# Last attention stage of a decoder: score comparison and negation of the maxima move from VectorE to GpSimd, and the stage's order table changes

## The chip, the cores and the metric

The kernel runs on one core of one Trainium2 chip. The metric is the device time of one execution in microseconds (us), the median of several executions.

## The reference

A decoder of two layers on 32 sequences of 128 tokens with 128 channels. The change lies in the cross attention of the second layer, whose reference is, cut to what matters:

```python
def _L1_xattn_ref(query, key, value, Wq, bq, Wk, bk, Wv, bv, Wo, bo):
    NUM_HEADS = 16
    SPARSITY = 0.1
    ...
    rel = jnp.einsum('bhqd,bhkd->bhqk', q, k) * scale
    k_per_query = max(1, int(K * SPARSITY))          # 12 of 128
    top_rel = jax.lax.top_k(rel, k_per_query)[0]
    threshold = top_rel[..., -1:]
    attn = jnp.where(rel < threshold, -jnp.inf, rel)
    attn = jax.nn.softmax(attn, axis=-1)
    out = jnp.einsum('bhqk,bhkd->bhqd', attn, v)
    ...
x = x + _L1_xattn_ref(_layernorm(x, axis=-1), ctx_1024, ctx_1024, ...)
```

For each of 16 heads and each query, only the 12 largest of 128 scores keep a weight. The other stages (self attention and cross attention of layer 0, a mixture of 8 experts, self attention of layer 1, a routed mixture of 64 experts) stay as they are.

## The kernel before

The program runs stage after stage, with a barrier of all engines between them; the residual stream lies in SBUF (`xres`). The stage in question is `layer1_cross_attention`, where names begin with c1_ (c_ in the profile). It works on one sequence at a time, with four slots (`SL = 4`): every tile has four copies and each slot has two PSUM banks, so that four sequences are under way at once, one period apart.

The work of a sequence is cut into tasks, each on one engine. In their order, with the engine and the task's name:

- front: VectorE `norm` (`norm_stats`, L174 to L179), GpSimd `power` (L1465), VectorE `centre` (L1510), TensorE `turn` (L1647, L1648), ScalarE `turned` (L1581, L1583), TensorE `project` (L1653, L1654), ScalarE `high` (L1587, L1589), VectorE `low` (L1516, L1518), TensorE `spread` (16 matmuls, L1663), ScalarE `spread` (L1593, L1595), TensorE and ScalarE `value` (L1641, L1672, L1599)
- scores, in four groups g of four heads: TensorE `scores` (L1685), ScalarE `scores` (L1604: copy into `sc`)
- selection, for each group: VectorE `top8` (four MAX8, L1526), VectorE `rest` (L1532: the negated maxima `nmx`; L1535: four MATCH_REPLACE8 that blot out the eight found), ScalarE `exps` (four activations, L1611, with `nmx` as bias), VectorE `next8` (four MAX8 on what is left, L1543; the 12th largest is the threshold), VectorE `above` (L1550: 512 scores compared with the thresholds, 1 or 0 into `over`), GpSimd `keep` (L1472: `sc` = `over` times `ex`)
- end: TensorE `turn_weights` (four transposes, L1698), ScalarE `weights` (L1617), TensorE `weigh` (L1706), ScalarE `heads` (L1621), TensorE `turn_heads` (L1714), VectorE `divide` (L1557, L1559), TensorE `turn_out` (L1719), ScalarE `out_turned` (L1625), TensorE `project_out` (L1641, L1725), VectorE `add` (L1566)

The order of the tasks on each engine is not written by hand. `timetable` gets a list of tasks (engine, name, length in us, what they follow), a period of 19.0 us and a latency of 0.35 us; it lays them into a cyclic table, and may split a task there around others. `run` then emits on each engine all tasks of all four slots in the order of their starts in the table, unsplit, in a loop of seven turns with four sequences each, with the first turn's early tasks ahead of it and the last turn's late ones behind it. Each engine works strictly in that order and waits at each task for its semaphores. So the lengths in the list decide only the order. Of the waits around the change: `keep(g)` waits for `over` and `ex`; `exps(g)` waits for `nmx` and for `keep(g-1)`; `above(g)` waits for `next8(g)` and `keep(g-1)`; `centre` waits for `power`.

## Time and profile before

| | us |
|---|---|
| median of 3 executions | 2753.68 (2751.69 to 2754.26) |
| the profiled execution, its own time | 2757.23 |
| span in its profile | 2755.1 |
| first and last `power` of the stage (of 32), from the span's start | 1574.7 and 2136.1 |
| stage's last `add` | 2173.9 |

The span lies 2.1 us under the profiled execution's own time. Busy shares over the whole span: TensorE 72%, VectorE 60%, ScalarE 51%, GpSimd 22%; the stage in question takes some 600 us of the 2755. In timelines a row is the start in us, the duration in us, the engine, the line, the operation, output<-input, its shape and count, and in brackets the idle time just before it with what ended it.

### The profile page before, as it was taken

The numbers are of one execution on the slowest core, as the hardware profiler recorded it, in microseconds if no ns is written. First come the engines' busy times: TensorE is split into PE (matmuls) and PEld (weight loads), VectorE is DVE, ScalarE is ACT, GpSimd is POOL, SyncE is SP. The second block draws the span as 40 slices with busy tenths as digits, with TensorE's granted clock in tenths as the row PEclk, the third lists the DMA queues.
The fourth block names the chain that finished last, engine by engine and source line by source line (L and its number), as shares of the span: only waits on it lengthen the run. The fifth ranks groups of instructions, "written<-read, shape, count | busy, mean of one in ns | idle before, by whom it ended". The sixth has DMA issues, their size and how long they took to land. (4 is left out here: it accounts for less than half of the span.)

```text
span 2755.1 us, 51144 instructions
## 1 busy us (share of the span) xinstructions
PE 1995.3 (72%) x16620; PEld 1529.9 (56%) x16621; DVE 1644.8 (60%) x5771; ACT 1402.9 (51%) x3556; POOL 608.8 (22%) x696
## 2 busy tenths in 40 slices
PE   5899999768999969999999567777777530077300
PEld 4656656565677748888888545555555320067200
DVE  1444444444777746666666399999999781044222
ACT  2666666416899945554555266666666420034100
POOL 0000000010101001111111022322222377700376
PEclk8999999857999979999999765555555555588655
DMA  3000000040000000000000000000000131144322
GB/s 93 6 4 5 4 5 4 3 183 24 17 10 17 2 23 2 1 0 0 0 0 0 10 5 5 4 3 4 4 4 1 49 98 50 50 157 144 96 64 59
DMA packets 83523, 83.34 MB, mean 30 GB/s; under 512 B 19855, under 2 KB 64060, under 8 KB 81852
## 3 DMA queue, kind: packets, MB, share of 16 engines
q1 hardware_dynamic: 75196, 64.90, 7.5%
q0 software_dynamic: 8192, 16.79, 1.9%
q8 instruction: 66, 1.08, 0.2%
q14 instruction: 69, 0.57, 0.1%
HBM read 45.99 MB, written 35.67 MB: 30 GB/s over the span
## 5 line engine op out<-in xcount | busy, mean ns | idle before, releaser
L899 DVE TENSOR_TENSOR f_hidden_low<-f_hidden,f_hidden_high 128x512 f16<-128x512 f32 x256 | 184.3, 724 | 108.8 <-ACT f_hidden_high L1016 108.0
L1472 POOL TENSOR_TENSOR c_sc<-c_over,c_ex 128x512 f32<-128x512 bf16 x128 | 148.8, 1162 | 381.0 <-DVE c_over L1550 327.1
L1246 ACT ACTIVATE s_ex<-s_bank,s_nmx 128x128 f32<-128x128 f32 x512 | 145.9, 368 | 160.1 <-DVE s_nmx L1201 160.1
L1611 ACT ACTIVATE c_ex<-c_sc,c_nmx 128x128 f32<-128x128 f32 x512 | 163.5, 391 | 66.5 <-POOL c_sc L1472 49.1
L461 ACT ACTIVATE eh<-bank,nmx 128x128 f32<-128x128 f32 x512 | 146.2, 372 | 95.1 <-DVE nmx L398 95.0
L1012 ACT ACTIVATE f_hidden<-f_up,f_b 128x512 f32<-128x512 f32 x256 | 174.8, 683 | 20.9 <-PE f_up L969 20.7
L1140 POOL TENSOR_TENSOR s_rstd<-s_mom,s_neghalf 128x1 f32<-128x1 f32 x128 | 70.2, 549 | 489.4 <-DVE s_mom L179 489.4
L981 PE MATMUL f_down<-f_w_high,f_hidden_high 128*128 128x128 f16 x1024 | 174.8, 219 | 1.7 <-DVE f_hidden_low L899 1.7
L981 PE MATMUL f_down<-f_w_high,f_hidden_low 128*128 128x128 f16 x1024 | 174.8, 219 | 0.0
L981 PE MATMUL f_down<-f_w_low,f_hidden_high 128*128 128x128 f16 x1024 | 174.8, 219 | 0.0
L2189 PE MATMUL e_bank<-e_ident,e_xg 128*128 128x128 f32 x192 | 35.0, 321 | 187.5 <-DMA e_xg<-slots_in 187.5
L1902 POOL DMA_INDIRECT e_yg<-slots_out,e_address x128 | 122.1, 954 | 212.9 <-DMA slots_out<-e_yo 172.4
L398 DVE TENSOR_REDUCE nmx<-bank 128x4 f32<-128x512 f32 x128 | 88.5, 691 | 135.0 <-PE bank L551 134.9
L1016 ACT CAST f_hidden_high<-f_hidden 128x512 f16<-128x512 f32 x256 | 158.2, 618 | 8.1
L1698 PE MATMUL c_bank<-c_ident,c_sc 128*128 128x128 f32 x512 | 129.3, 403 | 31.2 <-POOL c_sc L1472 30.1
L1304 PE MATMUL s_bank<-s_kt,s_qt 64*128 64x128 f32 x1024 | 149.7, 287 | 0.0
L335 POOL TENSOR_TENSOR rstd<-mom,neghalf 128x1 f32<-128x1 f32 x64 | 35.2, 549 | 497.6 <-DVE mom L378 497.6
L1304 PEld LDWEIGHTS s_bank<-s_kt,s_qt 64*128 64x128 f32 x1024 | 125.0, 189 | 34.0 <-issue 34.0
L1893 POOL DMA_INDIRECT slots_in<-e_xn,e_address x128 | 127.0, 992 | 47.9 <-issue 41.5
L1535 DVE MATCH_REPLACE8 c_rest<-c_top,c_sc 128x128 f32<-128x128 f32 x512 | 135.0, 273 | 0.0
L2107 ACT CAST e_xh<-e_bank 128x512 f16<-128x512 f32 x48 | 27.4, 585 | 208.7 <-PE e_bank L2189 208.6
L2189 PEld LDWEIGHTS e_bank<-e_ident,e_xg 128*128 128x128 f32 x192 | 25.1, 166 | 189.8 <-DMA e_xg<-slots_in 188.8
(351 smaller groups left out, 5877.1 us busy)
## 6 DMA issues: line engine op xcount, KB each, us to landing
slots_in<-r_zeros SPq DMA_DIRECT2D x12, 1024.0 KB
e_xg<-slots_in SPq DMA_DIRECT2D x48, 256.0 KB, 2.8
slots_out<-e_yo SPq DMA_DIRECT2D x48, 256.0 KB, 2.3
f_w<-in_L_ffn_W SPq DMA_DIRECT2D x16, 256.0 KB, 2.9
e_staged<-in_L_ffn_keys SPq DMA_DIRECT2D x16, 256.0 KB, 3.1
e_staged<-in_L_ffn_values SPq DMA_DIRECT2D x16, 256.0 KB, 3.3
xres<-in_x SPq DMA_DIRECT2D x4, 512.0 KB, 6.0
cx<-in_ctx SPq DMA_DIRECT2D x32, 64.0 KB, 1.7
```

Of the source, the lines that this page charges most:

```text
L461: m = act.activation(eh[:, s, h * P:(h + 1) * P], bank[s][g % 2][:, h % HG * P:(h % HG + 1) * P], ACT.Exp, bias=nmx[:, s, h:h + 1])
L899: eng.tensor_tensor(hidden_parts[1][:, n % RING, c, :], hidden[:, n % RING, c, :], hidden_parts[0][:, n % RING, c, :], ALU.subtract).then_ ...
L981: m = pe.matmul(down[n % DOWN][:, k * P:(k + 1) * P], hidden_parts[x][:, n % RING, c, k * P:(k + 1) * P], w2_parts[w][:, n // GROUPS, c * ...
L1012: act.activation(hidden[:, n % RING, c, :], up[j % UP][:, :], func, bias=b1[:, s, c:c + 1] if b1_dram is not None else 0.0).then_inc(hidde ...
L1016: act.copy(hidden_parts[0][:, n % RING, c, :], hidden[:, n % RING, c, :]).then_inc(hidden_high, 1)
L1246: m = act.activation(ex[:, s, h * P:(h + 1) * P], bank[s][g % 2][:, h % HG * P:(h % HG + 1) * P], ACT.Exp, bias=nmx[:, s, h:h + 1])
L1304: m = pe.matmul(out[:, j * P:(j + 1) * P], qt[r, s, HG * (g % 2) + j, :], kt[r, s, :], start=False, stop=True, skip_group_check=True, tile ...
L1472: pool.tensor_tensor(sc[:, s, g * 512:(g + 1) * 512].rearrange("p (h k) -> p h k", h=HG), over[:, s, :, :], ex[:, s, :].rearrange("p (h k) ...
L1535: m = dve.match_replace(rest[:, s, h % HG, :], top[:, s, h, :], sc[:, s, h * P:(h + 1) * P], -3.0e38)
L1611: m = act.activation(ex[:, s, h % HG * P:(h % HG + 1) * P], sc[:, s, h * P:(h + 1) * P], ACT.Exp, bias=nmx[:, s, h:h + 1])
L1698: m = pe.transpose(bank[s][g % 2][:, j * P:(j + 1) * P], sc[:, s, h * P:(h + 1) * P], ident[:, :])
L1893: pool.indirect_dma_start(xs, bass.IndirectOffsetOnAxis(ap=address[:, q, k:k + 1], axis=0), xn[:, q, :], None).then_inc(scattered, 16)
```

## The change

GpSimd gets two new tasks for each group: `negate(g)` (the negated maxima, as a multiplication by a constant -1 tile) and `above(g)` (the comparison, now four instructions of 128x128 with the threshold as a per-partition scalar, in place of one of 128x512). VectorE loses the instruction that wrote `nmx` and the comparison. `exps(g)` now follows `negate(g)`. In the list of tasks the lengths of VectorE's `top8`, `rest` and `next8`, of ScalarE's `exps` and of GpSimd's `keep` change too, and with them the order on all engines.

```diff
--- before.py
+++ after.py
@@ -1384,11 +1384,11 @@
         top, next_ = sb("top", [P, SL, H, 8]), sb("next", [P, SL, H, 8])
         nmx = sb("nmx", [P, SL, H])
         ex, pt = sb("ex", [P, SL, HG * P]), sb("pt", [P, SL, H * P])
-        over = sb("over", [P, SL, HG, P], BF16)
+        over, minus = sb("over", [P, SL, HG, P], BF16), sb("minus", [P, 1])
         rcp, ao, aot = sb("rcp", [P, SL, H]), sb("ao", [P, SL, P]), sb("aot", [P, SL, P])
         bank = [[ctx.enter_context(nc.psum_tensor(f"c1_bank{s}{b}", [P, 512], F32)) for b in range(2)]
                 for s in range(SL)]
-        picks = sem("picks")
+        picks, pgate = sem("picks"), sem("pgate")
         w_in, consts_g, parts_ready, bias_in, vsteps, vgate, tgate = (
             sem("w_in"), sem("consts_g"), sem("parts"), sem("bias_in"), sem("vsteps"), sem("vgate"), sem("tgate"))
         ctx_in = Stage(nc, "c1", "ctx_in", SL)
@@ -1411,12 +1411,13 @@
              ("act", "value", 0.20, [("pe", "value")])] +
             score_tasks("scores", 0.5, "act", "scores", 0.5, [("act", "spread")], [("act", "value")]) +
             [task for g in range(NG) for task in (
-                ("dve", ("top8", g), 0.85, [("act", ("scores", g))]),
-                ("dve", ("rest", g), 0.95, [("dve", ("top8", g))] + ([("dve", ("next8", g - 1))] if g else [])),
-                ("act", ("exps", g), 1.15, [("dve", ("rest", g))] + ([("pool", ("keep", g - 1))] if g else [])),
-                ("dve", ("next8", g), 0.85, [("dve", ("rest", g))]),
-                ("dve", ("above", g), 0.75, [("dve", ("next8", g))] + ([("pool", ("keep", g - 1))] if g else [])),
-                ("pool", ("keep", g), 1.25, [("dve", ("above", g)), ("act", ("exps", g))]))] +
+                ("dve", ("top8", g), 1.10, [("act", ("scores", g))]),
+                ("pool", ("negate", g), 0.30, [("dve", ("top8", g))]),
+                ("dve", ("rest", g), 1.40, [("dve", ("top8", g))] + ([("dve", ("next8", g - 1))] if g else [])),
+                ("act", ("exps", g), 1.55, [("pool", ("negate", g))] + ([("pool", ("keep", g - 1))] if g else [])),
+                ("dve", ("next8", g), 1.10, [("dve", ("rest", g))]),
+                ("pool", ("above", g), 1.60, [("dve", ("next8", g))] + ([("pool", ("keep", g - 1))] if g else [])),
+                ("pool", ("keep", g), 1.20, [("pool", ("above", g)), ("act", ("exps", g))]))] +
             [task for g in range(NG) for task in (
                 ("pe", ("turn_weights", g), 0.85,
                  [("pool", ("keep", g)), ("act", ("scores", NG - 1))] + ([("act", ("weights", g - 2))] if g > 1 else [])),
@@ -1457,14 +1458,31 @@
             pool.memset(va[:, :, :, DH + 1:VW], 0.0).then_inc(consts_g, 1)
             pool.memset(va[:, :, :, DH:DH + 1], 1.0).then_inc(consts_g, 1)
             pool.memset(onesb[:, :], 1.0).then_inc(consts_g, 1)
-            pool.wait_ge(consts_g, 4)
-            open_stages(pool, t.rstd)
+            pool.memset(minus[:, :], -1.0).then_inc(consts_g, 1)
+            pool.wait_ge(consts_g, 5)
+            open_stages(pool, t.rstd, t.nmx, t.over, t.kept)
 
             def power(s, i):
                 pool.wait_ge(t.var.sem[s], t.var.at(i))
                 pool.tensor_tensor(rstd[:, s:s + 1], mom[:, s, 1:2], neghalf[:, :],
                                    ALU.pow).then_inc(t.rstd.sem[s], 1)
 
+            def negate(s, i, g):
+
+                pool.wait_ge(t.top8.sem[s], t.top8.at(i, g))
+                pool.tensor_tensor(nmx[:, s, g * HG:(g + 1) * HG], top[:, s, g * HG:(g + 1) * HG, 0],
+                                   minus[:, :].to_broadcast([P, HG]), ALU.mult).then_inc(t.nmx.sem[s], 1)
+
+            def above(s, i, g):
+
+                pool.wait_ge(t.next8.sem[s], t.next8.at(i, g))
+                pool.wait_ge(t.kept.sem[s], t.kept.at(i, g - 1))
+                pool.sem_inc(pgate, 1)
+                for h in range(g * HG, (g + 1) * HG):
+                    m = pool.tensor_scalar(over[:, s, h % HG, :], sc[:, s, h * P:(h + 1) * P],
+                                           next_[:, s, h, KEEP - 9:KEEP - 8], None, ALU.is_ge)
+                m.then_inc(t.over.sem[s], 1)
+
             def keep(s, i, g):
 
                 pool.wait_ge(t.over.sem[s], t.over.at(i, g))
@@ -1472,11 +1490,11 @@
                 pool.tensor_tensor(sc[:, s, g * 512:(g + 1) * 512].rearrange("p (h k) -> p h k", h=HG), over[:, s, :, :],
                                    ex[:, s, :].rearrange("p (h k) -> p h k", h=HG), ALU.mult).then_inc(t.kept.sem[s], 1)
 
-            run(pool, order["pool"], TURNS, {"power": power, "keep": keep})
+            run(pool, order["pool"], TURNS, {"power": power, "negate": negate, "above": above, "keep": keep})
 
         @block.vector
         def _(dve):
-            open_stages(dve, t.var, t.xn, t.low, t.top8, t.nmx, t.rest, t.next8, t.over, t.kept, t.ao)
+            open_stages(dve, t.var, t.xn, t.low, t.top8, t.rest, t.next8, t.ao)
             dve.wait_ge(w_in, 16 * 14)
 
             for part in COPIES:
@@ -1529,8 +1547,8 @@
             def rest_of_scores(s, i, g):
 
                 dve.wait_ge(t.top8.sem[s], t.top8.at(i, g))
-                dve.tensor_scalar(nmx[:, s, g * HG:(g + 1) * HG], top[:, s, g * HG:(g + 1) * HG, 0], -1.0, None,
-                                  ALU.mult).then_inc(t.nmx.sem[s], 1)
+                dve.wait_ge(t.next8.sem[s], t.next8.at(i, g - 1))
+                dve.sem_inc(vgate, 1)
                 for h in range(g * HG, (g + 1) * HG):
                     m = dve.match_replace(rest[:, s, h % HG, :], top[:, s, h, :], sc[:, s, h * P:(h + 1) * P], -3.0e38)
                 m.then_inc(t.rest.sem[s], 1)
@@ -1542,14 +1560,6 @@
                 for h in range(g * HG, (g + 1) * HG):
                     m = dve.max(next_[:, s, h, :], rest[:, s, h % HG, :])
                 m.then_inc(t.next8.sem[s], 1)
-
-            def above(s, i, g):
-
-                dve.wait_ge(t.next8.sem[s], t.next8.at(i, g))
-                dve.wait_ge(t.kept.sem[s], t.kept.at(i, g - 1))
-                dve.tensor_tensor(over[:, s, :, :], sc[:, s, g * 512:(g + 1) * 512].rearrange("p (h k) -> p h k", h=HG),
-                                  next_[:, s, g * HG:(g + 1) * HG, KEEP - 9:KEEP - 8].to_broadcast([P, HG, P]),
-                                  ALU.is_ge).then_inc(t.over.sem[s], 1)
 
             def divide(s, i):
                 dve.wait_ge(t.ot_ps.sem[s], t.ot_ps.at(i))
@@ -1567,7 +1577,7 @@
 
             run(dve, order["dve"], TURNS, {
                 "norm": norm, "centre": centre, "low": low, "top8": top8, "rest": rest_of_scores,
-                "next8": next8, "above": above, "divide": divide, "add": add}, steps, SL * 3)
+                "next8": next8, "divide": divide, "add": add}, steps, SL * 3)
 
         @block.scalar
         def _(act):
```

In the loop, GpSimd's order for one sequence before (`power`, then four `keep`):

```order
L1465 TENSOR_TENSOR c_rstd<-c_mom,c_neghalf 128x1
L1472 TENSOR_TENSOR c_sc<-c_over,c_ex 128x512 x4
L1465 TENSOR_TENSOR c_rstd<-c_mom,c_neghalf 128x1
L1472 TENSOR_TENSOR c_sc<-c_over,c_ex 128x512 x4
L1465 TENSOR_TENSOR c_rstd<-c_mom,c_neghalf 128x1
```

And after the change, from one `power` (L1467) over one period to the next; L1482 is `above`, L1473 `negate`, L1490 `keep`:

```order
L1467 TENSOR_TENSOR c_rstd<-c_mom,c_neghalf 128x1
L1482 TENSOR_SCALAR c_over<-c_sc,c_next 128x128 x4
L1473 TENSOR_TENSOR c_nmx<-c_top,c_minus 128x4
L1490 TENSOR_TENSOR c_sc<-c_over,c_ex 128x512
L1482 TENSOR_SCALAR c_over<-c_sc,c_next 128x128 x4
L1473 TENSOR_TENSOR c_nmx<-c_top,c_minus 128x4
L1490 TENSOR_TENSOR c_sc<-c_over,c_ex 128x512
L1482 TENSOR_SCALAR c_over<-c_sc,c_next 128x128 x4
L1473 TENSOR_TENSOR c_nmx<-c_top,c_minus 128x4
L1490 TENSOR_TENSOR c_sc<-c_over,c_ex 128x512
L1482 TENSOR_SCALAR c_over<-c_sc,c_next 128x128 x4
L1473 TENSOR_TENSOR c_nmx<-c_top,c_minus 128x4
```

By the table these are `power`, `above(1)`, `negate(2)`, `keep(1)`, `above(2)`, `negate(3)`, `keep(2)`, `above(3)`, `negate(0)` of the next sequence, and (below the last row) `keep(3)`, `above(0)`, `negate(1)`, `keep(0)` and the next `power`. `power` of the next sequence stands between `keep(0)` and `keep(1)` of this one in both; now `above(0)` and `negate(1)` stand ahead of that `keep(0)`.

TensorE's order in the front of sequence 2 (banks 20 and 21), before, from `turn` to the first of the 16 matmuls of `spread`:

```order
L1647 MATMUL c1_bank21<-c1_ident,c1_cx 128x128
L1648 MATMUL c1_bank20<-c1_ident,c1_xn 128x128
L1653 MATMUL c1_bank21<-c1_xt,c1_wq 128x128
L1654 MATMUL c1_bank20<-c1_ct,c1_wk 128x128
L1714 MATMUL c1_bank00<-c1_ident,c1_ot 128x128 x4
L1698 MATMUL c1_bank11<-c1_ident,c1_sc 128x128 x4
L1663 MATMUL c1_bank21<-c1_qh,c1_pick_qh 128x128
```

And the same stretch after the change (L1657 and L1658 are `turn`, L1708 `turn_weights`, L1663 and L1664 `project`, L1716 `weigh`, L1673 `spread`):

```order
L1657 MATMUL c1_bank21<-c1_ident,c1_cx 128x128
L1658 MATMUL c1_bank20<-c1_ident,c1_xn 128x128
L1708 MATMUL c1_bank10<-c1_ident,c1_sc 128x128 x4
L1708 MATMUL c1_bank01<-c1_ident,c1_sc 128x128 x4
L1663 MATMUL c1_bank21<-c1_xt,c1_wq 128x128
L1664 MATMUL c1_bank20<-c1_ct,c1_wk 128x128
L1716 MATMUL c1_bank01<-c1_pt,c1_va 32x128 x4
L1708 MATMUL c1_bank11<-c1_ident,c1_sc 128x128 x4
L1673 MATMUL c1_bank21<-c1_qh,c1_pick_qh 128x128
```

Two `turn_weights` (group 0 of the sequence before, group 3 of the one before that) now stand between `turn` and `project`, and `weigh(0)` and `turn_weights(1)` between `project` and `spread`. On ScalarE, `high` now stands ahead of `exps(2)` with `weights(3)` between them, and `exps(3)` stands between `value` and `scores(0)`, where before it stood ahead of `value`. On VectorE, `centre` follows `top8(2)` at once, where before `next8(1)` stood between them.

## Rows read from the trace of the kernel before

**Rows 1.** The page's second part: busy tenths in 40 slices of 68.9 us.
```profile
DVE  1444444444777746666666399999999781044222
...
PEclk8999999857999979999999765555555555588655
```

**Rows 2.** Windows: busy time of each engine in 100 us inside the stage.
```profile
1800.00:1900.00 100.00, 72.70 (x526) 50.48 (x525) 92.55 (x441) 66.11 (x179) 28.12 (x28) 0.59 0.01 4
```

**Rows 3.** Source line of `power`: durations in ns, first and last start.
```profile
L1465 POOL TENSOR_TENSOR c_rstd<-c_mom,c_neghalf x32: 548/548/551, 1574.7 to 2136.1; 128x1 f32<-128x1 f32 x32
```

**Rows 4.** Groups of instructions: busy us, mean ns | idle before, releasers.
```profile
L1611 ACT ACTIVATE c_ex<-c_sc,c_nmx 128x128 f32<-128x128 f32 x512 | 163.5, 391 | 66.5 <-POOL c_sc L1472 49.1 <-DVE c_nmx L1532 17.5
L1472 POOL TENSOR_TENSOR c_sc<-c_over,c_ex 128x512 f32<-128x512 bf16 x128 | 148.8, 1162 | 381.0 <-DVE c_over L1550 327.1 <-ACT c_ex L1611 53.9
...
L1550 DVE TENSOR_TENSOR c_over<-c_sc,c_next 128x512 bf16<-128x512 f32 x128 | 88.0, 688 | 2.9
...
L1532 DVE TENSOR_SCALAR c_nmx<-c_top 128x4 f32<-128x4 f32 x128 | 55.9, 437 | 1.1
```

**Rows 5.** Timelines of GpSimd and VectorE at one `keep`.
```profile
1858.55 1.17 POOL L1472 TENSOR_TENSOR c_sc<-c_over,c_ex 128x512 f32<-128x512 bf16 x1 [4.23 <-DVE c_over L1550]
...
1858.59 1.16 DVE L1532 TENSOR_SCALAR c_nmx<-c_top 128x4 f32<-128x4 f32 x1
```

**Rows 6.** Timeline of VectorE over one lap of the stage's ring.
```profile
1835.11 0.87 DVE L1526 MAX8 c_top<-c_sc 128x8 f32<-128x128 f32 x4 [0.42 <-ACT c_sc L1604]
...
1837.93 0.85 DVE L1543 MAX8 c_next<-c_rest 128x8 f32<-128x128 f32 x4
...
1841.73 0.28 DVE L174 BATCH_NORM_STATS2 c_stat<-xres 128x6 f32 x1
...
1842.37 0.15 DVE L179 TENSOR_SCALAR c_mom<-c_mom 128x1 f32<-128x1 f32 x1
...
1854.09 0.87 DVE L1526 MAX8 c_top<-c_sc 128x8 f32<-128x128 f32 x4 [1.00 <-ACT c_sc L1604]
```

**Rows 7.** Timeline of a front at the low TensorE clock, from `turn_weights` to `project`.
```profile
1661.73 1.11 PE L1698 MATMUL c_bank<-c_ident,c_sc 128*128 128x128 f32 x4
...
1662.77 0.66 PE L1706 MATMUL c_bank<-c_pt,c_va 128*32 128x128 f32 x8
...
1663.32 0.34 DVE L1510 TENSOR_SCALAR c_xn<-xres,c_mom,c_rstd 128x128 f32 x1
...
1663.71 0.48 PE L1647 MATMUL c_bank<-c_ident,c_cx 128*128 128x128 f32 x1 [0.28 <-DVE c_xn L1510]
1663.98 0.42 PE L1648 MATMUL c_bank<-c_ident,c_xn 128*128 128x128 f32 x1
...
1664.76 0.79 PE L1653 MATMUL c_bank<-c_xt,c_wq 128*128 128x128 f32 x2 [0.35 <-ACT c_xt L1583]
...
1665.34 0.63 PE L1654 MATMUL c_bank<-c_ct,c_wk 128*128 128x128 f32 x2
```

**Rows 8.** Timeline of another front at the low clock, `spread` to `value`.
```profile
1848.49 0.29 PE L1663 MATMUL c_bank<-c_qh,c_pick_qh 128*128 128x128 f16 x1 [1.06 <-DVE c_kl L1518]
...
1850.41 0.58 ACT L1595 CAST c_ks<-c_bank 128x512 f16<-128x512 f32 x1 [0.27 <-PE c_bank L1663]
...
1851.65 0.28 PE L1641 MATMUL c_bank<-c_bias,c_onesb 3*128 3x128 bf16 x1
...
1852.69 0.27 ACT L1599 COPY c_va<-c_bank 128x128 f32<-128x128 f32 x1 [0.52 <-PE c_bank L1672]
```

**Rows 9.** Timeline of TensorE: four transposes of `turn_weights` at the full clock.
```profile
1669.68 0.63 PE L1698 MATMUL c_bank<-c_ident,c_sc 128*128 128x128 f32 x4 [0.33 <-POOL c_sc L1472]
```

**Rows 10.** Groups of GpSimd in other places: its cheapest instruction and a one-input pass.
```profile
L937 POOL CAST f_w_high<-f_w 128x512 f16<-128x512 f32 x8 | 5.3, 668 | 0.0
...
L1456 POOL MEMSET c_neghalf<- 128x1 f32 x1 | 0.1, 98 | 3.7 <-POOLq L59 3.7
```

## Prediction

> **What bounds the kernel now.** I read the page's slices first: while the last attention runs (slices 24 to 31) VectorE stands at 9 tenths and TensorE's granted clock at 5 tenths [rows 1]. A window inside the stage says the same finer: VectorE busy 92.6 of 100 us, TensorE 72.7 at a mean granted clock of 0.59, ScalarE 66.1, GpSimd 28.1 [rows 2]. Of the two levels, 1.2 and 2.4 GHz, TensorE has the lower most of the time; a mean of 0.59 is about a fifth of the time at the upper. `power` runs once for each sequence, so its first and last start give the period: (2136.1 - 1574.7) / 31 = 18.11 us [rows 3]. All that the change does is to alter this period; each us of it is worth 31 us.
>
> It would be natural to say that VectorE is the bound and that work taken off it is gain. The timeline of one lap speaks against it. `top8(0)` starts at 1835.11 and again at 1854.09, and both times VectorE had waited for ScalarE's copy of the scores, 0.42 and 1.00 us [rows 6]. Those scores belong to the sequence whose `norm` started at 1841.73. So there is a ring, one lap for each sequence: `norm`, the whole front over four engines, `scores(0)`, `top8(0)`, `rest(0)`, `top8(1)`, `next8(0)`, `above(0)`, `add`, `rest(1)`, and the next `norm`. In this slow lap the front takes 12.36 us and VectorE's part 6.62 us [rows 6]. VectorE is full because its other tasks happen to fit under the front. Taking work off it shortens the ring only where that work stands in the ring.
>
> **The change, part by part.** *VectorE's work.* Per sequence it loses four comparisons at 0.688 and four negations at 0.437 us [rows 4], 4.5 us. The ring holds one comparison and two negations of it. The negation between `add` and `rest(1)` is dear only since it starts while a `keep` runs and ends with it: 1858.59 + 1.16 against 1858.55 + 1.17 [rows 5]. So VectorE's part of the ring loses some 0.6 + 1.1 + 0.1 and falls from 6.62 to 4.85 us.
>
> *GpSimd's new work.* `above` is four instructions. The nearest row is its own 128x512 product, 1162 ns with two inputs [rows 4]; with 98 ns as the fixed part, the cheapest instruction it has [rows 10], a quarter of it takes (1162 - 98) / 4 + 98 = 364 ns, so `above` takes 1.46 us. Bounds: a one-input pass of 128x512 takes 668 ns [rows 10], a quarter of it four times is 0.67 us if no fixed part counts; four times the one-column power, 0.548 [rows 3], is 2.2 us. I take 1.46, since the same tile is read. `negate` lies between 0.098 [rows 10] and 0.548 us [rows 3]; I take 0.2, near the low end, for the dear one raises to a power. GpSimd then has 0.55 + 4 x (0.2 + 1.46 + 1.16) = 11.8 us a sequence, well under the period: it is no bound by its sum. The Trainium skill's page "GPSIMD Engine Reference" (section on elementwise work, side by side) states 769 ns for 512 elements in its best one-input loop; by that `above` would take about 0.8 us plus fixed parts, an estimate nearer my low bound, and the ring would be some 0.5 us shorter.
>
> *The ring after.* GpSimd runs in order, and `above(0)`, `negate(1)`, `keep(0)` now stand ahead of the next `power`. So the ring leaves VectorE behind `next8(0)` and goes over GpSimd. `norm` itself is done 2.2 us behind `next8(0)` and is hidden. I count one lap from the end of `keep(0)`, with TensorE at its lower clock:
> 1. `norm`'s last instruction (0.15 [rows 6]) is of the kind that in [rows 5] ended only with `keep`, and will lie under `keep(0)`; then `power` 0.55 [rows 3], handoffs 0.1, `centre` to `turn` 0.39 (1663.32 to 1663.71 [rows 7]): 1.2.
> 2. `turn` 0.7 (1663.71 to 1664.40 [rows 7]): 1.9.
> 3. `turn_weights` twice, new here. One is 1.04 (1661.73 to 1662.77 [rows 7]): 4.0.
> 4. `project` 1.21 (1664.76 to 1665.97 [rows 7]): 5.2.
> 5. ScalarE's second copy of `high` 0.35 and `weights(3)`, one 128x512 copy, 0.58 [rows 8], because TensorE's next task, `weigh(0)`, needs it: 6.1.
> 6. `weigh(0)` some 0.5 (8 matmuls, 0.66 with overlap [rows 7]) and `turn_weights(1)` 1.04: 7.65. `low` on VectorE is done by about 6.2 and no longer decides.
> 7. `spread` 1.9 (1848.49 to 1850.41), ScalarE's last copy of it 0.58 [rows 8]: 10.15.
> 8. `turn_out` and `weigh(1)`, partly beside that copy, 0.2; `value` 1.04 (1851.65 to 1852.69), its copy 0.27 [rows 8]: 11.7.
> 9. `exps(3)`, now between `value` and `scores(0)`: 4 x 0.391 with overlaps [rows 4], 1.2; the scores' copy 0.58, handoff 0.1: 13.55.
> 10. `top8(0)` to the end of `next8(0)`: 1835.11 to 1838.78, less one short negation [rows 6]: 3.6, so 17.15.
> 11. `above(0)` 1.46, `negate(1)` 0.2, `keep(0)` 1.16, handoffs 0.2: 20.15.
>
> So the lap is 20.15 us if TensorE stays at 1.2 GHz. Its own terms in it are 0.7 + 2.1 + 1.2 + 0.5 + 1.04 + 1.9 + 1.04 = 8.5 us. Four transposes take 1.11 at the lower clock and 0.63 at the upper [rows 7, 9], so all of it at 2.4 GHz would take 43% less: 3.65 us, a lap of 16.5. The stretch from `turn` to `value` is denser for TensorE than before, since four tasks of other sequences fill its waits; I take 30% of the saving, 1.1 us, somewhat more than the fifth of the time of now. The lap is then 19.05 us, 0.94 more than 18.11, and 31 x 0.94 = +29 us. Fill and drain I leave at nothing: in the drain the lap decides no more, and what `above` adds to the last sequence's four groups (4 x 0.9) is about what the short VectorE queue gives back.
>
> The Trainium skill's page "SBUF — State Buffer" (section on who interferes with whom) states that a VectorE instruction in a 2-port mode and a GpSimd instruction exclude each other for their whole length. The trace agrees: 1.16 us for four columns. By this rule what is left of that kind on VectorE, in `norm` and `centre`, now meets a GpSimd that is busy twice as long. The place that I can point to is in term 1, worth 0.2 us a lap; without it the sum would be 6 us less.
>
> The profiled execution took 2757.2, 3.5 above the median of 2753.7. So 2786 for a profiled execution, and **2783 us** for the median.
>
> **The rivals.**
> - *TensorE goes fast (faster).* Place: the dense stretch in terms 2 to 8. Price: 3.65 us a lap. It decides from the point where 56% of it is had, (20.15 - 18.11) / 3.65. For it: TensorE has nearly no wait from `turn` to `value`. Against it: a longer lap makes its share of busy time smaller, and before, the dense stretches got only a fifth. At three quarters the lap is 17.4, 31 x (-0.7) = -22: 2732 us. A cheap `above` (low bound) pulls the same way, at most 0.7, since VectorE's own road to `centre` through `norm` and `top8(2)` then takes over. 20%.
> - *VectorE was the true bound (much faster).* Its work falls from 16.8 to 12.3 us a sequence; with a lap of 14, 31 x 4.1 = 127 us go: 2627. Against it: the waits of 0.42 and 1.00 for the scores [rows 6], which this case needs to vanish. 3%.
> - *GpSimd's instructions are dear.* With `above` 2.2 and `negate` 0.5 the lap is 20.1, +62: 2816. For it: its fixed parts are known only from idle places. 10%.
> - *The two cancel (same).* The lap ends within 0.18 us of 18.11. 11%.
>
> **How the numbers follow.** The forecast, a lap of 18.3 to 20, has the rest, 56%. A measurement of this kernel tells 0.2%, 5.5 us, from no change. Slower by more than that: 56 + 10 = 66%; the same 11%; faster 20 + 3 = 23%. The range goes from 2740 (a lap of 17.7, nearly two thirds of the clock's saving) to 2820 (20.25, all at the lower clock or GpSimd dear); beyond it lie half of the first rival, the second, and the top of the third.
>
> **What would show it.** `power` starts every 19 us. VectorE busy near 70% with its idle time in front of `top8(0)`, released by the scores' copy, 3 to 5 us a sequence, and not in front of `top8(1)` or `low`. GpSimd near 60%, `above` at 0.36 us an instruction. TensorE's `project` behind two `turn_weights`, and no wait of TensorE for `low` in front of `spread`. The forecast is wrong if VectorE stays over 85% busy, if the idle time stands in front of `centre` by more than 1 us (GpSimd dear), or if the granted clock in the stage rises over 0.75.

## The result and the profile after

| | before | after |
|---|---|---|
| median of 3 executions, us | 2753.68 | 2803.63 (2800.61 to 2806.41) |
| ratio to before | | 1.0183 (95%: 1.016 to 1.0206) |
| profiled execution / its span, us | 2757.23 / 2755.1 | 2803.63 / 2801.9 |
| lap of the stage, (last - first `power`) / 31, us | 18.11 | 19.65 |

The change makes the kernel 50 us slower, where +29 was forecast. 31 laps that are 1.54 us longer make 47.7 us; the ends of the stage and the other stages hold the rest. The page's slices, after (the stage is slices 24 to 31), beside [rows 1]:

```profile
PE   5999999688999969999999366666666530067300
DVE  1444444436677746666666466666666593044322
ACT  2666666317889935555555266666666430034100
POOL 0000000101010001111111377777777577700376
PEclk8999999758999979999999566656666555588655
```

Where VectorE stood at 9 it stands at 6, GpSimd is the fullest engine at 7, and none is full. The window of 100 us inside the stage says it finer, beside [rows 2]: columns are the stretch, its length, busy time of TensorE, its weight loads, VectorE, ScalarE and GpSimd, then TensorE's granted clock.

```profile
1800.00:1900.00 100.00, 62.37 (x503) 44.31 (x501) 65.44 (x375) 62.11 (x168) 76.31 (x128) 0.64 0.01 4
```

The groups of instructions, beside [rows 4], and the source lines of the comparison and of `power`, beside [rows 3] (durations in ns, least, median and longest):

```profile
L1482 POOL TENSOR_SCALAR c_over<-c_sc,c_next 128x128 bf16<-128x128 f32 x512 | 298.8, 601 | 116.1 <-DVE c_next L1561 103.4
...
L1544 DVE MAX8 c_top<-c_sc 128x8 f32<-128x128 f32 x512 | 111.1, 279 | 145.4 <-ACT c_sc L1614 144.6
```

```profile
L1482 POOL TENSOR_SCALAR c_over<-c_sc,c_next x512: 590/601/610, 1586.7 to 2209.5; 128x128 bf16<-128x128 f32 x171
L1467 POOL TENSOR_TENSOR c_rstd<-c_mom,c_neghalf x32: 540/567/574, 1572.0 to 2181.0; 128x1 f32<-128x1 f32 x32
```

The new comparison is 601 ns an instruction (583 in a row of four), not 364. It lasts 590 to 610 ns in all 512 cases, and `keep` as long as before, and `centre` takes its 0.33 to 0.35 us in every lap. So the lap is not longer because the two engines' instructions stretch each other: that rival is out. VectorE waits 145.4 / 32 = 4.5 us per sequence ahead of `top8`, nearly all of it for the scores' copy. One lap in the timeline (start, duration, engine, instruction, in brackets the idle time before and what ended it; cut to the ring), beside [rows 5 to 7]:

```profile
1842.28 0.85 DVE L1561 MAX8 c_next<-c_rest 128x8 f32<-128x128 f32 x4
1843.37 2.33 POOL L1482 TENSOR_SCALAR c_over<-c_sc,c_next 128x128 bf16<-128x128 f32 x4 [1.70 <-DVE c_next L1561]
1844.96 0.15 DVE L179 TENSOR_SCALAR c_mom<-c_mom 128x1 f32<-128x1 f32 x1
1845.67 0.20 POOL L1473 TENSOR_TENSOR c_nmx<-c_top,c_minus 128x4 f32<-128x4 f32 x1
1845.81 1.16 POOL L1490 TENSOR_TENSOR c_sc<-c_over,c_ex 128x512 f32<-128x512 bf16 x1
1846.93 0.57 POOL L1467 TENSOR_TENSOR c_rstd<-c_mom,c_neghalf 128x1 f32<-128x1 f32 x1
1847.65 0.35 DVE L1528 TENSOR_SCALAR c_xn<-xres,c_mom,c_rstd 128x128 f32 x1 [1.69 <-POOL c_rstd L1467]
1848.53 1.92 PE L1708 MATMUL c_bank<-c_ident,c_sc 128*128 128x128 f32 x8
1850.24 0.64 PE L1663 MATMUL c_bank<-c_xt,c_wq 128*128 128x128 f32 x2
1852.82 1.12 PE L1708 MATMUL c_bank<-c_ident,c_sc 128*128 128x128 f32 x4
1857.57 1.27 ACT L1621 ACTIVATE c_ex<-c_sc,c_nmx 128x128 f32<-128x128 f32 x4
1858.75 2.39 ACT L1614 COPY c_sc<-c_bank 128x512 f32<-128x512 f32 x4
1859.45 0.87 DVE L1544 MAX8 c_top<-c_sc 128x8 f32<-128x128 f32 x4 [5.03 <-ACT c_sc L1614]
1863.43 2.33 POOL L1482 TENSOR_SCALAR c_over<-c_sc,c_next 128x128 bf16<-128x128 f32 x4 [1.70 <-DVE c_next L1561]
```

This is the forecast ring, link by link: `next8(0)`, `above(0)`, `negate(1)`, `keep(0)`, `power`, `centre`, eight transposes of other sequences (1848.53) ahead of `project` (1850.24), another `turn_weights` ahead of `spread`, `exps(3)` ahead of the scores' copy, `top8(0)`. From `above(0)` to the next `above(0)` it takes 20.06 us. The two widest spots are GpSimd's piece, 1843.37 to 1846.97, 3.60 us, and the front, 1846.97 to 1859.45, 12.48 us.

The ring is not alone. Two more roads leave it at `centre` and come back later, and both go through GpSimd's queue: `next8(1)`, `above(1)`, `keep(1)`, `turn_weights(1)`; and on from `keep(1)` over `above(2)` and `keep(2)` to `exps(3)`. In the lap shown `keep(1)` ends at 1852.62, 0.20 us ahead of `turn_weights(1)`; where TensorE really waits for `keep(1)`, 0.14 to 0.15 us lie between the two, so the road has 0.05 us of slack. In laps in which TensorE has its upper clock around `spread`, GpSimd's roads are the longer ones, and `exps(3)` waits for `keep(2)`. And in every fourth lap `power` has to wait for `norm`. The rows of such a lap, and TensorE's granted clock (the third figure from the end) in the stretches 1847 to 1857 of the lap shown and 1814 to 1818 of this one:

```profile
1808.10 0.57 POOL L1467 TENSOR_TENSOR c_rstd<-c_mom,c_neghalf 128x1 f32<-128x1 f32 x1 [0.76 <-DVE c_mom L179]
1817.67 1.28 ACT L1621 ACTIVATE c_ex<-c_sc,c_nmx 128x128 f32<-128x128 f32 x4 [0.42 <-POOL c_sc L1490]
```
```profile
1847.00:1857.00 10.00, 8.02 (x54) 6.54 (x54) 6.60 (x37) 6.66 (x18) 8.10 (x14) 0.50 0.02 7
1814.00:1818.00 4.00, 3.15 (x38) 2.43 (x39) 1.49 (x9) 3.42 (x11) 3.78 (x7) 1.00 0.00 0
```

Of the last 23 laps ten are of this kind. From `power` to `top8(0)` they take 11.42 to 11.46 us, the others 12.2 to 12.6.

### The profile page after: what moved, and what is told of

It is laid out like the page before. It is cut to its first block and busy times, and to the rows that moved or that the text cites. A ratio compares the mean times of both kernels' runs of the same rounds, so it can differ in the third digit from the quotient of the medians.

```text
span 2801.9 us, 51687 instructions
## 1 busy us (share of the span) xinstructions
PE 1962.0 (70%) x16620; PEld 1509.0 (54%) x16621; DVE 1521.8 (54%) x5515; ACT 1406.8 (50%) x3556; POOL 920.8 (33%) x1337
## 3 DMA queue, kind: packets, MB, share of 16 engines
q8 instruction: 66, 1.08, 0.2%
## 5 line engine op out<-in xcount | busy, mean ns | idle before, releaser
L1482 POOL TENSOR_SCALAR c_over<-c_sc,c_next 128x128 bf16<-128x128 f32 x512 | 298.8, 601 | 116.1 <-DVE c_next L1561 103.4
L1544 DVE MAX8 c_top<-c_sc 128x8 f32<-128x128 f32 x512 | 111.1, 279 | 145.4 <-ACT c_sc L1614 144.6
L1490 POOL TENSOR_TENSOR c_sc<-c_over,c_ex 128x512 f32<-128x512 bf16 x128 | 148.6, 1161 | 0.1
L1903 POOL DMA_INDIRECT slots_in<-e_xn,e_address x128 | 127.0, 993 | 47.7 <-issue 41.5
```

Source lines behind the costliest of these rows:

```text
L1482: m = pool.tensor_scalar(over[:, s, h % HG, :], sc[:, s, h * P:(h + 1) * P], next_[:, s, h, KEEP - 9:KEEP - 8], None, ALU.is_ge)
L1490: pool.tensor_tensor(sc[:, s, g * 512:(g + 1) * 512].rearrange("p (h k) -> p h k", h=HG), over[:, s, :, :], ex[:, s, :].rearrange("p (h k) ...
L1903: pool.indirect_dma_start(xs, bass.IndirectOffsetOnAxis(ap=address[:, q, k:k + 1], axis=0), xn[:, q, :], None).then_inc(scattered, 16)
```

## The experiments

All twelve kernels were timed over several executions, beside the kernel before on the same chip; ratios are to that kernel. A lap is again (last - first `power`) / 31. The diffs are cut to what matters.

**The change's two halves.** new_order_old_engines keeps the new list of lengths but gives comparison and negation back to VectorE; old_order_new_engines is its mirror image.

```diff
+        order["pool"] = [task for task in order["pool"] if task[0] in ("power", "keep")]
+        order["dve"] = [task for done in order["dve"] for task in
+                        ([done, ("above",) + done[1:]] if done[0] == "next8" else [done])]
```
```diff
+        order["dve"] = [task for task in order["dve"] if task[0] != "above"]
+        order["pool"] = [task for name, s, late, g in order["pool"] for task in (
+            [(name, s, late, g)] if name == "power" else
+            ([("negate", s, late, 0)] if g == 0 else []) + [("above", s, late, g)] +
+            ([("negate", s, late, g + 1)] if g < NG - 1 else []) + [("keep", s, late, g)])]
```

> The changed kernel's order on all engines, but comparison and negation are VectorE's again (one 128x512 comparison right behind each next8, one negation in front of each rest). Ring theory: what bounds is the lap through the front, and the new order alone lengthens it (two turn_weights ahead of project, weigh(0) and turn_weights(1) ahead of spread, exps(3) ahead of the scores' copy). GpSimd's part in it falls from some 3.9 us to 2, but VectorE's norm comes later by comparison and negation, so the lap stays near 19.5 us and the kernel near 2800 us (2785 to 2815). Rival, that the work on GpSimd as such costs the 50 us (busy or port contention there): the time falls back to 2754 +- 10.

> The order of before on TensorE, ScalarE and VectorE, with comparison and negation on GpSimd as in the change. Ring theory: the lap now goes next8(0), above(0) 2.33, negate(1), keep(0), above(1) 2.33, negate(2), keep(1), exps(2), and high stands behind exps(2) in this order, so that it starts some 1.7 us later than before; lap 19 to 20 us, 2780 to 2815 us, about as the change. Rival, that only the new order costs: with the old order the gain of 4.5 us a sequence on VectorE shows, lap 14 to 17, below 2720 us.

Measured: 2842.0 us, ratio 1.0317 (1.0295 to 1.0338), lap 20.91; and 2797.12 us, 1.0155 (1.0136 to 1.0175), lap 19.52. With the old engines the new order costs 88 us, even more than was expected; with the new engines it costs 6.5, which is hardly more than the noise, as the two intervals overlap. The move to GpSimd loses 43 us under the old order and saves 38 under the new. The halves do not add up. What makes the new order so dear with VectorE's comparison was not followed further.

**The negation alone.** negate_only has the order and the comparison of before; GpSimd only negates, each maximum one group ahead, in front of `keep`.

```diff
+        order["pool"] = [task for name, s, late, g in order["pool"] for task in (
+            [(name, s, late, g)] if name == "power" else
+            ([("negate", s, late, 0)] if g == 0 else []) +
+            ([("negate", s, late, g + 1)] if g < NG - 1 else []) + [("keep", s, late, g)])]
```

> The kernel before with the negation alone on GpSimd (0.2 us each), comparison on VectorE, order of before. Ring theory: the lap loses the negation between add and rest(1), which took up to 1.16 us under keep, and two short ones; lap 18.1 to 17.0-17.4, 2753.7 - 22 to - 34: 2720 to 2732 us. Rival, that VectorE's work is worth nothing wherever it stands: 2754 +- 5. Rival, that all VectorE work counts: 4 x 0.36 us a lap, -45: 2709.

Measured: 2742.13 us, 0.9954 (0.9933 to 0.9974), lap 17.76: faster than before, by half of the least that was expected. The reason stands in the source line of the old negation:

```profile
L1532 DVE TENSOR_SCALAR c_nmx<-c_top x128: 156/170/1158, 1586.1 to 2160.4; 128x4 f32<-128x4 f32 x128
```

Its median is 170 ns, and 1158 the maximum; the mean of 437 in [rows 4] mixed several kinds. In nearly every lap of the kernel before, one of the four negations takes 0.85 us under a `keep`. The one between `add` and `rest(1)`, which stands in the ring, takes 1.15 in only 12 of the 31 laps and 0.16 in nearly all others; the lap of [rows 6] was one of the 12. From the fourth turn on, turns of four sequences with laps of 17.2 to 17.6 us alternate with turns of 18.4 to 19.1, and the 1.15 stands in the second kind; in negate_only all turns are of the first kind, with 17.1 to 17.9. In both kernels the last lap of a turn is longer, 18.8 to 19.6, as VectorE stands once in a turn (0.5 to 1.9 us) ahead of `norm` with nothing in the profile that it waits for, here in negate_only:

```profile
1714.14 0.29 DVE L174 BATCH_NORM_STATS2 c_stat<-xres 128x6 f32 x1 [1.92 <-issue]
```

So of the change's parts the negation is worth -11.6 us, the comparison on GpSimd +55.0 (from negate_only to old_order_new_engines, both in the old order), the new order +6.5, which is within the noise.

**The size of the comparison.** half_compare leaves out half of the comparison: only 64 of the 128 columns of each head are compared.

```diff
-                    m = pool.tensor_scalar(over[:, s, h % HG, :], sc[:, s, h * P:(h + 1) * P],
+                    m = pool.tensor_scalar(over[:, s, h % HG, 0:P // 2], sc[:, s, h * P:h * P + P // 2],
```

> The change, but above compares only the first 64 of 128 columns of each head (the other 64 keep their weights: part of the selection is left out). One instruction took 0.583 us for 128 columns. If most of it grows with the columns, it takes 0.3 to 0.35 and above 1.2 to 1.4 us; the ring has one above in a lap, so the lap falls by 1.0 +- 0.1 (19.65 to 18.6) and the time to 2770-2776 us. Rival, GpSimd's sum decides: 4 us of work a lap less, lap below 17, under 2730. Rival, a fixed cost of some 0.5 us an instruction: 2800.

Measured: 2776.15 us, 1.009 (1.0065 to 1.0115), lap 18.74.

```profile
1850.03 1.68 POOL L1483 TENSOR_SCALAR c_over<-c_sc,c_next 128x64 bf16<-128x64 f32 x4 [1.69 <-DVE c_next L1562]
```

Four take 1.68 us in place of 2.33, 0.65 less, and the lap is 0.91 less, more than one comparison gives. The stretches of the last 23 laps tell where it comes from. From `top8(0)` to `power` (the ring's own `above(0)`) the mean falls from 7.71 to 7.20 us: by 0.65 in three laps of four and by nothing in the fourth, in which `power` waits for `norm` anyway, now by 1.2 to 1.4 us. From `weigh(0)` to `spread`, where `above(1)` comes in through `keep(1)`, it falls by 0.12, and from the copy of `value` to that of the scores, where `above(2)` comes in through `keep(2)`, by 0.23: `exps(3)` waits for `keep(2)` in no lap any more. 64 columns are worth (0.583 - 0.42) = 0.163 us an instruction, 2.5 ns a column, which leaves 0.26 us fixed, an estimate from these two sizes.

**Power in front of keep.** power_early moves `power` two places up, ahead of `negate(1)` and `keep(0)`. power_early_odd_centre has besides `centre` in two instructions, of 127 columns and of one.

```diff
+        for at, task in enumerate(order["pool"]):
+            if task[0] == "power":
+                order["pool"].insert(at - 2, order["pool"].pop(at))
```

> The change with GpSimd's power two places earlier, behind above(0) and ahead of negate(1) and keep(0); nothing else. Ring theory: power no longer waits for keep(0), the front of the next sequence starts 1.36 us earlier, keep(0) ends 0.57 later; lap 19.65 to 18.3-18.7, so 2803.6 - 30 to - 42: 2762 to 2774 us. Rival, GpSimd bound by the sum of its work (76% busy, same sum): 2804 +- 5.

> As power_early, and centre written as two instructions of 127 and 1 columns. In power_early (2800.8 us, lap 19.43) power came early, but centre, 128x128 and of the kind that excludes GpSimd, started under keep(0) and ended with it (1.21 us instead of 0.35). norm's last instruction, one column, never waited in any run. Theory: the exclusion comes with the even number of columns (two at a time); 127 and 1 columns escape it, centre takes some 0.4 us, the lap falls by 0.8 to 18.6 and the time to 2770-2782 us. Rival: columns don't matter and both wait for keep: 2800 +- 5. Rival: something else than the ring bounds: 2800 +- 5 though centre is short.

Measured: 2800.83 us, 1.0173 (1.0154 to 1.0191), lap 19.43; and 2806.42 us, 1.0201 (1.0178 to 1.0225), lap 19.55. Both expectations fell. In power_early:

```profile
1857.50 0.57 POOL L1470 TENSOR_TENSOR c_rstd<-c_mom,c_neghalf 128x1 f32<-128x1 f32 x1
...
1858.18 1.17 POOL L1493 TENSOR_TENSOR c_sc<-c_over,c_ex 128x512 f32<-128x512 bf16 x1
1858.23 1.21 DVE L1531 TENSOR_SCALAR c_xn<-xres,c_mom,c_rstd 128x128 f32 x1 [0.43 <-POOL c_rstd L1470]
1859.35 0.86 DVE L1564 MAX8 c_next<-c_rest 128x8 f32<-128x128 f32 x4
```

`power` is early as meant, but `centre` now starts 0.05 us behind `keep` and ends with it: 1.21 us in place of 0.35. What is won in the queue, 1.0 us from `top8(0)` to `power`, is nearly lost in the exclusion, 0.84 us in `centre`. The trace of power_early_odd_centre says that an odd number of columns does not help. The one-column piece was short, but it starts only when `keep` has ended, and so says nothing of the exclusion (busy us, mean ns | idle before and its releaser):

```profile
L1531 DVE TENSOR_SCALAR c_xn<-xres,c_mom,c_rstd 128x127 f32 x26 | 31.0, 1191 | 8.1 <-POOL c_rstd L1470 8.1
L1533 DVE TENSOR_SCALAR c_xn<-xres,c_mom,c_rstd 128x1 f32 x26 | 6.8, 260 | 0.0
```

**The front.** front_first puts `project`, `spread` and `high` ahead of the `turn_weights`, `weigh` and `weights` that the new order had placed in front of them.

```diff
+        between = [("turn_weights", 0), ("turn_weights", 3)]
+        order["pe"] = ahead(order["pe"], ("project", [None]), ("turn_weights", 3))
+        between = [("weigh", 0), ("turn_weights", 1)]
+        order["pe"] = ahead(order["pe"], ("spread", [None]), ("turn_weights", 1))
+        between = [("weights", 0)]
+        order["act"] = ahead(order["act"], ("high", [None]), ("weights", 0))
```

> The change, with the front's tasks put ahead in two orders: TensorE runs project right behind turn (ahead of two turn_weights) and spread ahead of weigh(0) and turn_weights(1); ScalarE runs high ahead of weights(0). Ring theory: the front gets shorter until exps(3), which waits for keep(2), becomes what ends last: lap 19.65 to 18.2-18.8, 2758 to 2778 us. Rival, GpSimd (76% busy) and its waits bound: 2804 +- 5.

Measured: 2787.63 us, 1.0134 (1.011 to 1.0159), lap 19.10, 0.55 less. The tasks in terms 3 and 6 are in the ring, but worth only half of what was expected. GpSimd's road takes the rest: from `power` to `top8(0)` 20 of the last 23 laps take 11.41 to 11.49 us, the same figure as the laps at the upper clock after the change, with waits of `exps(3)` for `keep(2)` like this one:

```profile
1848.01 1.28 ACT L1639 ACTIVATE c_ex<-c_sc,c_nmx 128x128 f32<-128x128 f32 x4 [0.50 <-POOL c_sc L1508]
```

No lap comes under 18.94 us. The expectation had named this limit, and put it 0.15 to 0.75 us too low.

**Does VectorE's work count?** vector_filler gives VectorE twelve idle MAX8 per sequence (2.3 us a lap), four ahead of each of `next8(1)` to `next8(3)`; filler_last_group the same twelve, all ahead of `next8(3)`.

```diff
+                for h in range(3 * HG if g == NG - 1 else 0):
+                    dve.max(again[:, h, :], ident[:, :])
```

> The change with 12 idle MAX8 of 128 columns a sequence on VectorE (four ahead of next8 in groups 1 to 3), some 2.3 us of its work a lap, over half of what the change took from it, but none of it between top8(0) and norm. Ring theory: it lies in VectorE's wait for the scores; lap +0 to +0.3, 2804 to 2813 us. Rival, VectorE's work counts wherever it stands: 31 x 2.3, 2875 us.

> The same twelve idle MAX8 per sequence as in vector_filler (2.3 us of VectorE a lap), but ahead of next8 of the last group alone. Theory (the ring of a lap goes over GpSimd's keep of head group 0, the front and the scores; work of VectorE costs only where it delays what GpSimd hands to the next front's turn_weights): above(3) comes 2.3 us later but keep(3) is needed last, and VectorE waits 5 us after it: lap 19.65 to 19.8 us, 2800 to 2812 us. Rival (the amount of VectorE's work sets the lap, by whatever way vector_filler lost .81 us a lap): 20.3 to 20.6 us a lap, 2824 to 2835 us.

Measured: 2830.32 us, 1.0288 (1.0265 to 1.0312), lap 20.46; and 2806.16 us, 1.0197 (1.0158 to 1.0237), lap 19.64. The first lies between the theory's figure and the rival's, and the second tells that the loss was not VectorE's load: the same amount at another place costs next to nothing. Waits over the stage, in filler_last_group and after the change alone (who waits for whom: us in all, times, longest):

```profile
DVE c_top L1545 <- ACT c_sc L1617: 64.4, 30, 2.9
DVE c_top L1544 <- ACT c_sc L1614: 135.6, 30, 5.2
```

The wait is 4.5 us each after the change alone and 2.1 with the filler, which has just eaten half of it. In vector_filler the four in front of `next8(1)` (0.78 us) push `above(1)` and `keep(1)`, and TensorE's `turn_weights(1)`, which stands in front of `spread`, has to wait for that:

```profile
1839.91 0.85 DVE L1562 MAX8 c_again<-c_ident 128x8 f32<-128x128 f32 x4
...
1841.69 1.09 PE L1711 MATMUL c_bank<-c_ident,c_sc 128*128 128x128 f32 x4 [0.66 <-POOL c_sc L1491]
```

This is the second road, over `keep(1)` and `turn_weights(1)` into the front. 0.78 of the 2.3 us lies on it, and 0.81 a lap were lost: it had no slack. In this run `turn_weights(1)` waits for `keep(1)` in every lap.

**Does the norm count?** norm_ahead moves VectorE's `rest(1)` behind the next sequence's `norm`; negate_only_norm_ahead does so in negate_only.

```diff
+        rest1 = [task for task in order["dve"] if (task[0], task[3]) == ("rest", 1)]
+        order["dve"] = [task for task in order["dve"] if task not in rest1]
+        for name, s, late, g in rest1:
+            at = [n for n, task in enumerate(order["dve"]) if task[:2] == ("norm", (s + 1) % SL)][0]
+            order["dve"].insert(at + 1, (name, s, late or s == SL - 1, g))
```

> The change, with VectorE's rest(1) put behind the next sequence's norm, so that the norm's sums are ready 1.05 us earlier. Theory: GpSimd's power comes behind keep of head group 0 anyhow and waits for nothing else, so an earlier norm gains nothing: 2799 to 2809 us, lap 19.6 to 19.7 us; if anything top8(1)'s side comes a little later, up to +5. Rival (the ring goes over VectorE's selection and norm): .6 to 1.0 us a lap less, 2773 to 2785 us.

> negate_only (VectorE compares, GpSimd only negates) with the same reorder as norm_ahead. Here the comparison is on VectorE and the lap (17.76 us) is set by VectorE's own row of work, the norm at its end, and the front. Theory: the norm starts about a microsecond sooner and the lap falls by .6 to 1.0 us: 2712 to 2726 us, faster than both kernels. Rival (here too GpSimd's keep sets the start of the front): 2738 to 2746 us.

Measured: 2806.43 us, 1.0196 (1.0157 to 1.0235), lap 19.74, as the theory has it; and 2738.86 us, 0.9947 (0.9931 to 0.9962), lap 17.75, where negate_only has 17.76. In norm_ahead `power` no longer waits for `norm` in every fourth lap, but in that lap `centre` starts 1.0 to 1.2 us behind `power` in place of 0.8, and only 4 of the last 23 laps have the upper clock around `spread`, in place of ten; so the 0.15 us a lap of that wait did not show in the time. The time of the second is where its rival put it, but not by its mechanism. In its timeline:

```profile
1856.70 0.55 POOL L1475 TENSOR_TENSOR c_rstd<-c_mom,c_neghalf 128x1 f32<-128x1 f32 x1 [2.19 <-DVE c_mom L179]
...
1858.61 0.85 DVE L1559 MAX8 c_next<-c_rest 128x8 f32<-128x128 f32 x4
...
1859.39 0.33 DVE L1526 TENSOR_SCALAR c_xn<-xres,c_mom,c_rstd 128x128 f32 x1
```

`power` is done at 1857.25 and `centre` comes at 1859.39, straight behind `next8` and without a wait. There the ring runs along VectorE's own row down to `centre`; exchanging two tasks within that row changes nothing.

**A front that starts earlier.** negate_only_front_early moves what the last run pointed to:

```diff
+        ahead(order["dve"], "centre", [("top8", 2), ("next8", 1)])
+        ahead(order["act"], "high", [("exps", 2)])
+        ahead(order["pe"], "spread", [("turn_weights", 1)])
+        ahead(order["act"], "spread", [("weights", 1)])
```

> negate_only_norm_ahead gained nothing since VectorE's work ahead of the centre stayed the same in amount (lap 17.76 us). Here the centre goes ahead of top8(2) and next8(1) as well, ScalarE's high ahead of its exps(2), and TensorE's and ScalarE's spread ahead of turn_weights(1) and weights(1). Theory (with the comparison on VectorE the ring goes over VectorE's row from top8(0) to the centre and over the front; 1.15 us a lap of waiting ahead of top8(0) is all that is left to take): the front starts 1.7 us sooner and the lap falls by .5 to 1.15 us: 2703 to 2725 us. Rival (exps(2) and turn_weights(1), now behind the front's work, hold GpSimd's keep and the later weights up by as much): 2732 to 2745 us.

Measured: 2766.91 us, 1.0065 (1.0051 to 1.008), lap (2147.8 - 1569.8) / 31 = 18.65. Worse than either figure.

```profile
1851.46 0.85 DVE L1568 MAX8 c_next<-c_rest 128x8 f32<-128x128 f32 x4
...
1852.48 0.34 DVE L1543 SCALAR_TENSOR_TENSOR c_kl<-c_bank,c_bk,c_kh 128x128 f16<-128x128 f32 x1
...
1852.88 0.29 PE L1688 MATMUL c_bank<-c_qh,c_pick_qh 128*128 128x128 f16 x1 [1.48 <-DVE c_kl L1543]
```

`low` had kept its place behind `next8(2)`, so that the earlier `high` gained nothing, and `spread`, now in front of `turn_weights(1)`, lets TensorE stand 1.48 us. A gain of nothing, as the rival had it, was the nearer guess, but the wait that the trace shows is another one than it named. The best of all kernels here stay negate_only and negate_only_norm_ahead, half a per cent under before.

## Why the prediction was right, and where it was off

- **The ring.** Right: VectorE's 4.5 us of work go and the lap gets longer; the idle time stands in front of `top8(0)`, 5.03 us in the lap shown. That it is this ring is shown by half_compare (from `top8(0)` to `power` three laps of four lose just the 0.65 us of the shorter comparison) and filler_last_group (2.3 us more work on VectorE cost nothing).
- **Term 11, `above`.** This is the step that failed, by size: 2.33 us in place of 1.46, beyond even the upper bound of 2.2. The working took 98 ns as the fixed part and 2.1 ns a column; measured are 260 ns and 2.5. The fixed part had come from a constant fill, the upper bound from a one-column power: neither reads a tile and a per-partition scalar. 0.87 us a lap, 27 us of time. The rival "GpSimd's instructions are dear" had the comparison nearly right and the negation wrong; `negate` is 0.20, as taken. The sign that was named for it, idle time in front of `centre` above 1 us, is there: 1.69.
- **`norm` is hidden.** In three laps of four. In the last lap of a turn VectorE stands 2.2 to 2.5 us in front of `norm`, and `power` waits for it by 0.5 to 0.8 us: 0.15 us a lap that the sum does not have.
- **Term 1.** `norm`'s last instruction lies under GpSimd's `above` and takes its 0.15 all the same; the wait for `keep` did not come. From the end of `keep` to `turn` are 1.08, not 1.2.
- **Terms 1 to 9.** The lap shown has 12.48 us from the end of `keep(0)` to `top8(0)`, and the forecast 12.45, which is 13.55 less the 1.1 that the clock was to give back. That the two agree is luck. From 1847 to 1857 the granted clock is 0.50, the lower level, so this lap stands against the 13.55. The missing 1.1 us are mostly in terms 3 and 4: from the end of `turn` (1848.74) to the end of `project` (1851.29) are 2.55 us where the sum has 3.3, for TensorE's tasks overlap where the sum puts them end to end. The clock gives its share in other laps, the ten at the upper level, 0.8 to 1.1 us each, and there it is cut off by GpSimd's road to `exps(3)`. The order of the links was as forecast, and TensorE did not wait for `low`.
- **Term 10.** 1859.45 to 1863.19, 3.74 against 3.6.
- **The sum.** Over the last 23 laps the part from `top8(0)` to `power` takes 7.71 us, where terms 10 and 11 have 6.6: 0.87 of it is `above`, 0.15 the wait for `norm`, 0.14 term 10. The part from `keep(0)` to `top8(0)` takes 11.9, 0.5 less than forecast. So 19.05 became 19.65, with most laps between 19.1 and 20.1. 0.6 a lap make 18.6 of the 20.6 us by which the forecast was low; without the 0.5 on the other side the miss would have been nearly twice that.
- **The two rules.** The Trainium skill's page "SBUF — State Buffer" (section on who interferes with whom), by which such a VectorE instruction and a GpSimd instruction exclude each other: the trace agrees for `centre` in power_early, 1.21 us under a `keep` of 1.17, and for its 127 columns, but the one-column instruction of `norm` is not held up. The estimate from the Trainium skill's "GPSIMD Engine Reference" (section on elementwise work, side by side), 0.8 us for `above` plus fixed parts, lies well below the measured 2.33; with the 0.26 four times it would be 1.8.
- **What the argument missed.** In the negation's 437 ns several kinds were mixed, so its gain was counted too high for most laps (it had no effect on the forecast, whose ring went round it). And the roads over `keep(1)` to `turn_weights(1)` and over `keep(2)` to `exps(3)`, each with a comparison more, were not looked for: the first is as long as the ring in the lap shown, and both are longer where TensorE is fast. "It is no bound by its sum" was right for GpSimd (11.8 us forecast, some 15 measured, of a lap of 19.65), but the order of its queue bounds ten of 23 laps.

## What to carry to other kernels

Before work leaves the fullest engine, find the ring that repeats and ask which queue the work will stand in: here the comparison went from 0.69 us on VectorE to 2.33 us on GpSimd, in front of `power`, which the next sequence's front has to wait for. Then look for roads nearly as long: here the moved work lies on one road once, on a second twice and on a third three times, and once TensorE is fast the third decides. Where an instruction is split for another engine, its fixed part counts once for each piece; take it from an instruction of the same kind, or give the range room. And of a group's mean read the minimum, median and maximum too: the part of the change that paid, the negation, paid mostly in the laps with the maximum.

## What the runs showed of the hardware

- On GpSimd a comparison of 128x128 f32 with a per-partition scalar takes 0.583 us in a row of four, of 128x64 0.42: by these two sizes 0.26 fixed and 2.5 ns a column. A 128x4 product takes 0.20.
- VectorE's tensor-scalar form of 128x4, 128x127 and 128x128 that starts under the GpSimd product `keep` ends only with it (1.16 to 1.21 us where it starts at once behind it); the form of one column keeps its 0.15, under `above` after the change and under `keep` in 25 laps of negate_only_norm_ahead. Four MAX8 keep their 0.86 under GpSimd's work.
- Once in a turn of four sequences VectorE stands 0.5 to 2.5 us in front of `norm` with nothing that it waits for. In negate_only that lap is about 1.5 us longer. After the change most of it falls into idle time, but 0.5 to 0.8 us reach `power`.
